# One maximum operation for a head pair, and row maxima loaded by SP's queue, in the first attention of a transformer kernel

**Profile.** The page is one execution under the profiler, slowest core; times in us unless marked ns, Lnnn a source line. Parts: engine busy times, 40 slices in busy tenths (PEclk is TensorE's granted clock), DMA queues, the critical chain, the costliest instruction groups (busy, mean ns, idle before and its releaser), DMA issues. The chain is left out here.

```text
span 2546.2 us, 52390 instructions
## 1 busy us (share of the span) xinstructions
PE 2310.2 (91%) x18157; PEld 2090.7 (82%) x18157; DVE 1631.2 (64%) x3971; ACT 1170.8 (46%) x2328; POOL 1199.1 (47%) x1175
## 2 busy tenths in 40 slices
PE   3699999997359995999999999679999999999999
PEld 2488888886359994888888888679999999999998
DVE  5366767676648883777777776665555555555555
ACT  1255555554247772655655565323333333333332
POOL 4244445443520004888888877424343333434343
PEclk9699999998579998999999999789999999999999
DMA  4455555552246653333333332000000000000001
GB/s 134 124 114 116 118 115 125 118 111 103 78 158 237 238 202 100 83 83 82 80 82 83 81 78 66 12 19 20 12 19 12 12 19 12 19 12 19 12 12 52
DMA packets 140219, 201.84 MB, mean 79 GB/s; under 512 B 43850, under 2 KB 121362, under 8 KB 134418
## 3 DMA queue, kind: packets, MB, share of 16 engines
q1 hardware_dynamic: 120530, 163.72, 24.0%
q0 software_dynamic: 19520, 35.91, 5.3%
HBM read 106.49 MB, written 23.59 MB: 51 GB/s over the span
## 5 line engine op out<-in xcount | busy, mean ns | idle before, releaser
L2028 POOL TENSOR_TENSOR e_hid_s<-e_hid,e_hid_s 128x512 fp32r<-128x512 f32 (+1 forms) x231 | 271.5, 1175 | 548.1 <-ACT e_hid_s L2087 548.1
L2056 DVE TENSOR_TENSOR e_hid<-e_sg,e_ps_u 128x512 f32<-128x512 f32 (+1 forms) x231 | 145.6, 630 | 379.8 <-ACT e_sg L2080 320.5
L884 POOL TENSOR_SCALAR a_prob<-a_prob,a_row_inv 100x361 f32<-100x361 f32 x256 | 306.3, 1199 | 104.8 <-DVE a_row_inv L933 97.1
L2040 DVE SCALAR_TENSOR_TENSOR all_acc<-e_ps_d,e_wt,all_acc 128x256 f32<-128x256 f32 x825 | 343.0, 475 | 1.1 <-PE e_ps_d L61 1.1
L353 DVE TENSOR_REDUCE a_neg_max<-a_ps_e 100x1 f32<-100x361 f32 x512 | 249.0, 528 | 132.4 <-PE a_ps_e L566 128.3
L2087 ACT CAST e_hid_s<-e_hid 128x512 fp32r<-128x512 f32 (+1 forms) x231 | 132.9, 575 | 339.3 <-DVE e_hid L2056 225.4
L61 PE MATMUL a_ps_x<-a_ctx_s,a_wk_s 128*128 128x362 f32 x1152 | 244.0, 349 | 26.3 <-DMA all_lower<-in_lower 18.8
L2080 ACT ACTIVATE e_sg<-e_ps_g 128x512 f32<-128x512 f32 (+1 forms) x231 | 127.7, 553 | 241.0 <-PE e_ps_g L61 241.0
L61 PEld LDWEIGHTS a_ps_x<-a_ctx_s,a_wk_s 128*128 128x128 f32 x1152 | 197.5, 197 | 36.6 <-issue 20.5
L925 DVE TENSOR_REDUCE a_neg_max<-a_ps_s 100x1 f32<-100x361 f32 x256 | 135.6, 530 | 140.1 <-PE a_ps_s L1119 137.3
L61 PE MATMUL a_ps_x<-a_wv_s,a_ctx_s 128*128 128x512 f32 (+3 forms) x960 | 216.5, 361 | 4.2 <-DVE a_kl L986 1.3
(11 more groups left out here) (228 smaller groups left out, 5023.5 us busy)
## 6 DMA issues: line engine op xcount, KB each, us to landing
w_w<-in_w SPq DMA_DIRECT2D x40, 1024.0 KB, 6.6
a_ks<-a_kl SPq DMA_DIRECT2D x256, 90.5 KB, 2.1
a_ks<-a_kt_s SPq DMA_DIRECT2D x256, 90.2 KB, 2.9
a_ctx<-in_ctx POOLq DMA_DIRECT2D x32, 361.0 KB, 4.6
a_ks<-a_kt_s POOLq DMA_DIRECT2D x128, 90.2 KB, 3.1
a_ctx<-in_ctx SPq DMA_DIRECT2D x32, 361.0 KB, 3.5
a_qs<-q_parts SPq DMA_DIRECT2D x96, 100.0 KB, 5.0
fe_w<-in_we SPq DMA_DIRECT2D x17, 384.0 KB, 3.0
```

Source lines behind the costliest of these rows:

```text
L884: nc.gpsimd.tensor_scalar(prob[n % 6][:, 0:NK], prob[n % 6][:, 0:NK], row_inv[:, b % 2, h:h + 1], None, ALU.mult).then_inc(n_ready, 1)
L2028: nc.gpsimd.tensor_tensor(hid_s[q][1][:, 0:cols], hid[q][:, 0:cols], hid_s[q][0][:, 0:cols].bitcast(F32), ALU.subtract).then_inc(hid_low, 1)
L2040: nc.vector.scalar_tensor_tensor(acc[:, t, :], ps_d[k][:, 0:D], wt[p][:, t:t + 1], acc[:, t, :], ALU.mult, ALU.add).then_inc(acc_ready, 1)
L2056: nc.vector.tensor_tensor(hid[q][:, 0:cols], sg[q][:, 0:cols], ps_u[q][:, 0:cols], ALU.mult).then_inc(hid_ready, 1)
```

**Starting point.**

| what | value |
|---|---|
| median of 3 runs | 2548.35 us (2540.1 to 2554.29) |
| the profiled execution's own time | 2548.24 us |
| its span | 2546.2 us |
| PE busy | 2310.2 us (91%) |
| DVE busy | 1631.2 us (64%) |
| ACT busy | 1170.8 us (46%) |
| POOL busy | 1199.1 us (47%) |

**Task.**

```python
q = split_heads(Q @ Wq.T + bq)
k = split_heads(K @ Wk.T + bk)
v = split_heads(V @ Wv.T + bv)
scores = einsum('bhqd,bhkd->bhqk', q, k) * scale
attn = softmax(scores, axis=-1)        # subtracts each row's maximum
ctx = einsum('bhqk,bhkd->bhqd', attn, v)
...
x = x + attention0(layernorm(x), ctx_1024, ctx_1024, ...)
```

**Patch.** The two banks of `ps_e` become one tensor of two banks. `for_max` computes both heads of a pair and signals once; it waits until the maximum of the pair before is done. `reduce` takes both heads' maxima in one operation over both banks. `load_max` moves from GpSimd's program to SP's: half 1 ahead of the loading of Q and the stacking of K's high part, half 0 behind them.

```diff
--- before.py
+++ after.py
@@ -134,7 +134,8 @@
         xn = [m.sb(f"xn{j}", [S, D]) for j in two]
         xg = [m.sb(f"xg{j}", [P, DC, QB * S]) for j in two]
         q_s = [[m.sb(f"q_s{j}_{i}", [P, DC, QB * S], F32R) for i in two] for j in two]
-        ps_e = [m.ps(f"ps_e{j}") for j in two]
+        ps_e2 = m.ps("ps_e", (P, 1024))
+        ps_e = [ps_e2[:, j * 512:(j + 1) * 512] for j in two]
         ps_g = [m.ps(f"ps_g{j}", (P, 1024)) for j in two]
         ps_v = m.ps("ps_v")
         ps_x = m.ps("ps_x")
@@ -211,6 +212,13 @@
                         dst, src = stack_place(b, u, blk, 0)
                         sp.dma_start(dst, src).then_inc(k_high_stacked[b % 3], 16)
 
+            def load_max(b, half):
+                sp.wait_ge(mt_ready, 2 * b + half + 1)
+                for r in two:
+                    dst = qs[b // 2 % 2][96 + r:97 + r, half * PAIRS:(half + 1) * PAIRS, b % 2 * S:b % 2 * S + S]
+                    sp.dma_start(dst.bitcast(F32), mt[half][r * PAIRS:(r + 1) * PAIRS, :].bitcast(F32)
+                                   ).then_inc(m_loaded[half], 16)
+
             def store_q(g):
                 for i, ready in enumerate((q_high, q_low)):
                     sp.wait_ge(ready, DC * (g + 1))
@@ -226,10 +234,14 @@
                 sp.wait_ge(q_stored[j], 32 * QG // 2)
 
             for b in range(-2, NB):
+                if exists(b):
+                    load_max(b, 1)
                 if b % 2 == 0 and b >= 0 and exists(b + 2):
                     load_q((b + 2) // 2)
                 if exists(b + 2):
                     stack_k_high(b + 2)
+                if exists(b + 1):
+                    load_max(b + 1, 0)
 
         @block.gpsimd
         def _(pool):
@@ -256,13 +268,6 @@
                 nc.gpsimd.tensor_tensor(ctx_s[b % 3][1][:, :, :], ctx_t[b % 2][:, :, :],
                                         ctx_s[b % 3][0][:, :, :].bitcast(F32), ALU.subtract).then_inc(ctx_low, 1)
 
-            def load_max(b, half):
-                pool.wait_ge(mt_ready, 2 * b + half + 1)
-                for r in two:
-                    dst = qs[b // 2 % 2][96 + r:97 + r, half * PAIRS:(half + 1) * PAIRS, b % 2 * S:b % 2 * S + S]
-                    pool.dma_start(dst.bitcast(F32), mt[half][r * PAIRS:(r + 1) * PAIRS, :].bitcast(F32)
-                                   ).then_inc(m_loaded[half], 16)
-
             def add_bo(b):
                 nc.gpsimd.tensor_tensor(x[:, b, :], x[:, b, :], bo[:, :], ALU.add).then_inc(xb_ready, 1)
 
@@ -286,8 +291,6 @@
                 if exists(b + 4) and b + 4 >= 2:
                     pool.wait_ge(ctx_low, b + 3)
                     load_ctx(pool, b + 4)
-                if exists(b):
-                    load_max(b, 1)
                 if exists(b - 1):
                     if b == 1:
                         pool.wait_ge(bo_ready, 1)
@@ -296,8 +299,6 @@
                     stack_k_low(b + 2)
                 if exists(b + 3):
                     split_ctx(b + 3)
-                if exists(b + 1):
-                    load_max(b + 1, 0)
 
         @block.vector
         def _(dve):
@@ -345,17 +346,17 @@
             dve.wait_ge(bo_done, 1)
             nc.vector.tensor_tensor(bo[:, :], ps_x[0:S, 0:D], bo[:, :], ALU.add).then_inc(bo_ready, 1)
 
-            def reduce(b, h):
-                n = b * H + h
-                dve.wait_ge(e_done, n + 1)
-                if b >= 2 and h % PAIRS == 0:
-                    dve.wait_ge(m_split, 2 * (b - 2) + h // PAIRS + 1)
-                nc.vector.tensor_reduce(neg_max[:, b % 2, h:h + 1], ps_e[n % 2][0:S, 0:NK], AX.X, ALU.max,
+            def reduce(b, pair):
+                dve.wait_ge(e_done, b * PAIRS + pair + 1)
+                if b >= 2 and pair % 4 == 0:
+                    dve.wait_ge(m_split, 2 * (b - 2) + pair // 4 + 1)
+                heads = ps_e2[0:S, :].rearrange("p (j n) -> p j n", j=2)
+                nc.vector.tensor_reduce(neg_max[:, b % 2, 2 * pair:2 * pair + 2], heads[:, :, 0:NK], AX.X, ALU.max,
                                         negate=True).then_inc(max_ready, 1)
 
             def split_max(b, half):
                 n = 2 * b + half
-                dve.wait_ge(max_ready, b * H + half * PAIRS + PAIRS)
+                dve.wait_ge(max_ready, b * PAIRS + half * 4 + 4)
                 if n >= 2:
                     dve.wait_ge(mt_done, n - 1)
                 at = slice(half * PAIRS, (half + 1) * PAIRS)
@@ -396,8 +397,7 @@
                     if s == 0 and exists(b - 2):
                         add_out(b - 2)
                     if exists(b + 1):
-                        reduce(b + 1, 2 * s)
-                        reduce(b + 1, 2 * s + 1)
+                        reduce(b + 1, s)
                     if s in (0, 2) and exists(b + 2):
                         k_lower(b + 2, s // 2)
                     if s == 3 and exists(b - 1):
@@ -559,12 +559,15 @@
                                            start=True, stop=True)
                 ins.then_inc(g_done, 1)
 
-            def for_max(b, h):
-                n = b * H + h
-                if n >= 2:
-                    pe.wait_ge(max_ready, n - 1)
-                nc.tensor.matmul(ps_e[n % 2][0:S, 0:NKE], qs[b // 2 % 2][0:96, h, b % 2 * S:b % 2 * S + S],
-                                 ks[b % 3][0:96, h // 2, 0:NKE], start=True, stop=True).then_inc(e_done, 1)
+            def for_max(b, pair):
+                n = b * PAIRS + pair
+                if n >= 1:
+                    pe.wait_ge(max_ready, n)
+                for j in two:
+                    ins = nc.tensor.matmul(ps_e[j][0:S, 0:NKE],
+                                           qs[b // 2 % 2][0:96, 2 * pair + j, b % 2 * S:b % 2 * S + S],
+                                           ks[b % 3][0:96, pair, 0:NKE], start=True, stop=True)
+                ins.then_inc(e_done, 1)
 
             def weighted(b, g):
                 if g == 0:
@@ -656,8 +659,7 @@
                             pe.wait_ge(k_high_stacked[(b + 1) % 3], HIGH_STACKED * ((b + 1) // 3 + 1))
                             pe.wait_ge(k_low_stacked[(b + 1) % 3], LOW_STACKED * ((b + 1) // 3 + 1))
                             pe.wait_ge(q_loaded[(b + 1) // 2 % 2], GROUP_Q * ((b + 1) // 4 + 1))
-                        for_max(b + 1, 2 * s)
-                        for_max(b + 1, 2 * s + 1)
+                        for_max(b + 1, s)
                     if s < 2 and exists(b + 2):
                         pe.wait_ge(*x_bank_free)
                         project_k(b + 2, s)
```

**Forecast.** The prediction took TensorE to set the pace, idling mostly for the row maxima's DMA and VectorE's maximum. It summed 2548 + 6 (pairing) + 6 (SP's queue) = 2560 us, range 2530 to 2588.

**After the run.** The kernel now needs 2.5% more time.

The changed kernel took 2609.91 us (median, 2600.35 to 2615.82), against 2544.22 us (2536.76 to 2554.29) for the kernel before on the same chip. The ratio is 1.0254, 95% interval 1.0226 to 1.0283, so about 65 us were lost. The forecast was 2560 us with a range of 2530 to 2588.

What follows compares the result with a forecast made beforehand.

Steps and rivals of the forecast that it cites:

- The pairing: Scores and combined maximum: each of two TensorE waits per batch grows by about one maximum, partly hidden; 0.2 us per batch, 6 us.
- The maxima in SP's queue: Half 0's row maxima: SP free some 0.3 us later than GpSimd issues, behind larger DMAs; 0.2 us per batch, 6 us.
- Half 1 has slack either way: Row maxima of half 1: their DMAs have slack whether GpSimd or SP issues them; no time added to the sum.
- strongest way to a faster kernel: SP free sooner, maxima landing right after the copy: most of 0.8 us wait per batch goes, 26 us less some 12; 2534 us.

**Why the prediction was wrong.**

The prediction said slower by 12 us, 2560 us; the change made the kernel slower by about 65 us (ratio 1.0254). The direction was right; one term of the sum, 6 us for the row maxima's DMAs in SP's queue, was too small by a factor of about nine, since its mechanism was another.

**The pairing, forecast 6 us.** The prediction said that with both heads' maxima in one operation TensorE waits longer for VectorE, and that part of it disappears in the wait for the row maxima's DMA. That is what the trace shows, at nearly twice the size. With the pairing alone the kernel took 2552.82 us (ratio 1.0042, 1.0027 to 1.0056), about 11 us more than before. From 200 to 500 us, the wait of TensorE's weight loads for VectorE rose from 9.9 to 22.0 us, and their wait for the maxima's DMA fell from 15.3 to 3.6 us. The combined maximum brought hardly any relief: 0.91 us in place of 0.97 us for a pair. On top of the move to SP the pairing added nothing that shows: 2611.66 us with the move alone, 2609.91 us with both.

**The maxima in SP's queue, forecast 6 us.** This is the step that failed. The prediction compared when SP becomes free with when GpSimd had issued, found 0.3 us between them, and took every other transfer to stay where it was. With the move to SP alone, and one maximum per head as before, the kernel took 2611.66 us (ratio 1.0285), the whole loss. Yet the place of the two DMAs for heads 0 to 7 (half 0) behind the stacking of K is not by itself what costs: with them ahead of the last two of the eight stacking DMAs the time stayed at 2609.56 us, and TensorE waited mostly for stacked K instead.

**The main cause: the move put two bulk loads ahead of transfers that TensorE waits for.** "Half 1 has slack either way" was true of the data, and false of the queue: what stands behind a wait in an engine's program is held up with it. SP now waits for the maxima of heads 8 to 15 (half 1) before it loads Q (in one batch it issues those maxima at 328.31 us and Q's loads from 329.64 us on), so that Q's 600 KB start 3.8 us ahead of the stacking of K instead of 8.2 us. GpSimd no longer issues half 0's maxima before the next context, and SP issues them behind eight stackings, 2.0 us after ScalarE's copy instead of 1.0 us. So the context's 361 KB go out 0.9 us ahead of the maxima (0.4 us in a batch in which no Q is loaded) instead of 1 us behind them. In a batch with both loads the DMA engines' share rose from 0.67 to 1.06 over 8.5 us, and TensorE's wait for the maxima reached 3.08 us. With both loads taken out of that stretch, and the maxima still in SP's queue behind the stacking, the kernel took 2552.37 us (ratio 1.0034, 1.0017 to 1.0051), the time of the pairing alone; the share in that stretch was 0.57. So the ratio's fall from 1.0254 to 1.0034, 2.2% or about 56 us, is what these two loads cost in the changed kernel, and about 10 us are left for the pairing.

The Trainium skill says on the page "DMA: Bandwidth & Descriptors", in the section "Issuing engines are not separate DMA queues", that transfers started by different engines run on the same 16 DMA engines and interleave. The trace agrees: a load issued by GpSimd delayed what SP had issued, and holding that load back alone brought the ratio from 1.0254 to 1.0183, about 18 us.

**How the two loads share the loss** is not settled to a few microseconds. The context alone held back gave a ratio of 1.0183 (1.0155 to 1.0211), Q alone put first 1.0209 (1.0167 to 1.0251), against 1.0254 with neither (1.0226 to 1.0283), so the gain from Q alone is not clear of noise. Against the kernel with both out of the way, at 1.0034, Q in the way costs 1.5%, the context in the way 1.75%, and both together 2.2%. The two costs overlap: each load by itself is enough for most of the loss, and taking out one gains little while the other stays. Why they overlap was not isolated. Nor is it shown what the move would cost with the context issued just when it was before; with both loads out it was issued later than that.

**The prediction's strongest way to a faster kernel**, 2534 us with the maxima landing right after their copy, did not come about even with both loads out of the way: SP then issued them 1.3 us after the copy, later than GpSimd had (1.0 us).

**What to carry to other kernels.**

When an instruction with a wait moves from one queue to another, look at its neighbours in both: what stood behind it in the old queue can now go earlier, and what stands behind it in the new one later. A small transfer that must land soon is priced by the traffic that shares the DMA engines at that moment, so compare the DMA share of that stretch before and after, not the issue time alone. And if the order within a train of transfers is turned round, and the wait changes its name while the time stays, look for what was put in front of the end of the train.

**What the runs showed of the hardware that was not expected.**

A long wait of TensorE costs more than its own length. After the wait of 3.08 us in the changed kernel, six products of K's projection took 2.01 us; after a short wait 1.16 us. First the line behind the long wait and the one a batch later, then the stretches of both with their granted clock (the last column but two, 1.00 being 2.4 GHz):

```profile
344.78 2.01 PE L61 MATMUL a_ps_x<-a_ctx_s,a_wk_s 128*128 128x362 f32 x6
...
362.81 1.16 PE L61 MATMUL a_ps_x<-a_ctx_s,a_wk_s 128*128 128x362 f32 x6
```

```profile
344.60:346.60 2.00, 2.00 (x9) 1.83 (x8) 0.91 (x1) 0.65 (x1) 0.00 (x0) 0.51 0.00 0
362.70:364.00 1.30, 1.30 (x10) 1.23 (x9) 0.91 (x1) 0.65 (x1) 0.00 (x0) 1.00 0.06 13
```

The granted clock was 0.51 behind the long wait, which is the lower of TensorE's two levels, 1.2 GHz, and 1.00 in the other stretch. Ahead of the second line TensorE had waited 1.30 us. Over the whole kernel this is the smaller part of the loss: TensorE's busy time rose from 2310.2 to 2321.0 us, 11 of the 58 us by which the span grew. With the move to SP alone it rose to 2334.1 us, at a granted clock of 0.93 from 200 to 500 us, against 0.99 in the kernel before. It does not explain how the two loads share the loss: it would make two collisions in one batch dearer than the sum of each by itself, and the runs show them cheaper (2.2% against 1.5% and 1.75%).
